# Layer 1 of a graph network: a hardware loop of ten rounds of six blocks against 64 blocks written out

**Profiler page.** The page is one execution under the profiler, slowest core; times in us unless marked ns, Lnnn a source line. Parts: engine busy times, 40 slices in busy tenths (PEclk is TensorE's granted clock), DMA queues, the critical chain, the costliest instruction groups (busy, mean ns, idle before and its releaser), DMA issues. The chain is left out here.

```text
span 3291.8 us, 58821 instructions
## 1 busy us (share of the span) xinstructions
PE 3107.8 (94%) x21252; PEld 2687.2 (82%) x21252; DVE 2454.5 (75%) x3391; ACT 2147.7 (65%) x2225; POOL 1638.6 (50%) x758
## 2 busy tenths in 40 slices
PE   0799999999999999999999799999999999999998
PEld 0688888888888888888889688888888888888887
DVE  7999999999999999999996865544455544555444
ACT  5898989898989898988896544444343444444443
POOL 4898989898989898989894000000000000000000
PEclk9999999999999999999999899999999999999999
DMA  6898889897889888888894865555655555555553
GB/s 231 223 232 217 238 218 238 221 236 210 241 219 233 220 231 222 225 224 236 222 238 106 289 222 194 196 193 197 205 202 195 201 195 200 196 193 196 193 197 122
DMA packets 532636, 696.95 MB, mean 212 GB/s; under 512 B 416688, under 2 KB 466288, under 8 KB 466288
## 3 DMA queue, kind: packets, MB, share of 16 engines
q1 hardware_dynamic: 532336, 692.97, 71.8%
HBM read 575.28 MB, written 16.94 MB: 180 GB/s over the span
## 5 line engine op out<-in xcount | busy, mean ns | idle before, releaser
L332 POOL TENSOR_TENSOR logits<-logits,scores 128x2048 f32<-128x2048 f32 x256 | 1178.0, 4603 | 157.8 <-ACT logits L368 157.8
L879 DVE TENSOR_TENSOR edges_lo<-edges,edges_hi 128x1024 fp32r<-128x1024 f32 x512 | 627.6, 1226 | 689.2 <-ACT edges_hi L802 688.7
L802 ACT ACTIVATE edges_hi<-edges 128x1024 fp32r<-128x1024 f32 x512 | 542.8, 1061 | 844.9 <-PE a_acc L985 821.1
L594 PE MATMUL acc<-x_parts,pe_hi 128*128 128x256 f16 x5120 | 865.0, 275 | 19.0 <-issue 19.0
L979 PE MATMUL a_acc<-edges_hi,support 128*128 128x512 f32 x2048 | 800.7, 391 | 19.5 <-DVE support L871 19.5
L982 PE MATMUL a_acc<-edges_lo,support 128*128 128x512 f32 x2048 | 797.4, 389 | 0.0
L985 PE MATMUL a_acc<-edges_hi,support 128*128 128x512 f32 x2048 | 797.3, 389 | 0.0
L594 PE MATMUL acc<-x_parts,pe_lo 128*128 128x256 f16 x2560 | 703.4, 275 | 0.0
L771 POOL MEMSET passed<- 128x1 f16 x240 | 24.8, 103 | 1289.4 <-DMA edges<-in_adj_turned 1289.4
L464 DVE TENSOR_SCALAR absent<-logits 128x2048 f32<-128x2048 f32 x256 | 586.4, 2291 | 45.1 <-issue 44.4
L472 DVE CUSTOM_DVE_ANT_0 logits<-logits,absent 128x2048 f32<-128x2048 f32 x256 | 584.5, 2283 | 0.2
(11 more groups left out here) (80 smaller groups left out, 2378.2 us busy)
## 6 DMA issues: line engine op xcount, KB each, us to landing
logits<-in_adj SPq DMA_DIRECT2D x256, 1024.0 KB, 5.5
edges<-in_adj_turned SPq DMA_DIRECT2D x256, 1024.0 KB, 4.8
y_rows<-y SPq DMA_DIRECT2D x64, 130.0 KB, 2.7
y_in<-y_rows SPq DMA_DIRECT2D x16, 520.0 KB, 3.8
x_again<-y_rows SPq DMA_DIRECT2D x16, 520.0 KB, 5.8
logits<-in_x SPq DMA_DIRECT2D x4, 2048.0 KB, 16.8
y<-in_x SPq DMA_DIRECT2D x64, 128.0 KB, 2.3
out<-y SPq DMA_DIRECT2D x16, 512.0 KB, 3.0
```

The costliest lines, as they stand in the source:

```text
L332: pool.tensor_tensor(chunk(o + 1, k, 2), chunk(o, k, 2), scores[:, k * GROUP:(k + 2) * GROUP], ALU.mult).then_inc(scaled, 1)
L594: mm = pe.matmul(acc[off % 2][:, 0:D], weights[:, tile], x_parts[:, j, part, :], start=(j == 0 and weights is hi and part == 0), stop=(j = ...
L802: act.activation(high[:, k % RING, :], edges[:, c % PLACES, k % 2 * GROUP:(k % 2 + 1) * GROUP], ACT.Copy).then_inc(hi_ready, 1)
L879: dve.tensor_tensor(low[:, k % RING, :], edges[:, k // 2 % PLACES, k % 2 * GROUP:(k % 2 + 1) * GROUP], high[:, k % RING, :].bitcast(F32), ...
```

**Timings so far.**

| | us |
|---|---|
| median of three runs | 3297.41 |
| lowest and highest | 3288.11, 3300.95 |
| the profiled execution | 3293.6 |
| its span, first to last instruction | 3291.8 |
| PE busy | 3107.8 |
| DVE busy | 2454.5 |
| ACT busy | 2147.7 |
| POOL busy | 1638.6 |

**Reference program.**

```python
# layer 1 of the kernel (the reference's layer 0)
scores = x @ H_v                                   # 8192
logits = where(adj != 0, adj * scores[None, :], lowest)
weights = softmax(logits, axis=1), 0 where adj == 0
x = layernorm(x + weights @ x)
# layer 2 of the kernel (the reference's layer 1)
A = adj + eye;  d = sum(A, axis=1) ** -0.5
x = layernorm(x + relu((d[:, None] * A * d[None, :]) @ (x @ W.T)))
```

**Modification.** In layer 1's `periods` the three parts become one Python loop over all periods, with `r` = 0 and the number of the period as a constant. Each engine's program then holds every block, no instruction of layer 1 reads a register for a wait's value or an address, and there is no jump back. `does`, `ahead` and `static_below`, which knew the first and last blocks already, are as before. Neither the order in which an engine issues its work nor a buffer, a semaphore, or anything in layer 2 differs.

```diff
         def periods(eng, period):
-            for t in (-3, -2, -1, 0):
-                period(0, t, t)
-            with eng.Fori(0, 10) as r:
-                for off in range(1, 1 + UNROLL):
-                    period(r, off, None)
-            for t in (61, 62, 63, 64):
+            for t in range(-3, NB + 1):
                 period(0, t, t)
```

**Estimate beforehand.** DVE was taken to bound layer 1, losing time at nine jumps back. The profiled 3293.6 us minus 47.5, with register work and fetches at 0, gave 3246.1; with a little of the median, 3247 us, range 3235 to 3263.

**Outcome.** The kernel now needs 1.3% less time.

The changed kernel takes 3251.8 us in the median of four runs (3251.3 to 3252.6), beside 3296.1 us before. The ratio is 0.9873, with a 95% interval of 0.9861 to 0.9885. The profiled execution took 3251.71 us with a span of 3249.9, that is 41.9 us less than before. The forecast was 3247 us. The first row is the page's busy line, to be held against the earlier trace rows: the instructions are the same in number, and what went is nearly all idle time. PE's busy time is 17 us less too.

What follows compares the result with a forecast made beforehand.

Steps and rivals of the forecast that it cites:

- What bounds layer 1 and where it loses time: Layer 1: DVE has least room, 25.68 us busy in 26; it loses 44.4 us in nine "issue" waits at round boundaries.
- Removed, 47.5 us: Layer 1's loop: nine jumps back go, 42.5 us by `mark` distances plus 5.1 for the first boundary; 47.5 taken.
- The pauses lie side by side, DVE's the longest: First round boundary: DVE idle 5.1 us, PE 1.8, ACT waiting 2.9 at most; their prices may not be added.
- Register arithmetic: Waits and addresses in layer 1's blocks: gain taken as 0, about 2 us possible, upper bound 19 us.
- the order of the queues and the waits stays the same: Layer 1's queues: nothing moved, same order, waits, DMAs and semaphore counts, nothing behind a new wait on SP or POOL.
- Fetches in sequence: Layer 1's sixty written-out blocks: fetching the added code in sequence costs 0, as rounds already fetch without "issue" waits.
- rival 2: Written-out code stalls at fetch crossings: 3438 us by PE's queue, 3314 us by DVE's 13 pieces; chance 0.03.
- As many packets as before: Instruction queues q14 and q8 in layer 1: they move about as many packets as before the change.
- No "issue" wait on DVE, PE or its weight loads: Sign in the changed kernel's profile: none of these shows an "issue" wait in layer 1.
- Granted clock 1.00 in layer 1: PE's clock: 1.00 all through layer 1, where it averaged 0.62 between 304 and 308 us after a boundary.
- first product of layer 2 at 1783 us: Start of layer 2: its first matmul at about 1783 us in place of 1830.6, layer 2 the same length.
- Rival 3: Another engine had caught up in the pauses and now sets layer 1's pace: about 3262 us; chance 0.06.

Runs made afterwards that it cites:

- PE's order: The changed kernel with the two waits of PE's `turn` in the other order, lo_ready first: 3247.9 us, ratio to before 0.9862.

**Why the prediction held, and where it missed.**

- *What bounds layer 1 and where it loses time.* Right. DVE's nine pauses were the jumps, and they went.
- *Removed, 47.5 us.* Right as far as it goes: twelve blocks a round remove five jumps and 22.7 us, 4.5 each where the sum has 5.3, and in the changed kernel no long "issue" wait is left on DVE or in PE's products. From DVE's first `mark` to its 253rd, the first of the last block, the trace has 1687.8 us before and 1645.2 after, 42.6 less.
- *The pauses lie side by side, DVE's the longest.* Right in the main, by the kernels with DVE alone written out and DVE alone in a loop. They overlap, but not fully: 25.1 and 36.7 us of boundary time are together more than 47.5, and each is less.
- *Register arithmetic, "I take 0", between 0 and 19 us gained.* This term missed, in sign too: the change from registers to constants cost 0.063 us a block, 3.8 us in 60 blocks. DVE did get quicker, by 0.04 us a block or 2.4 us, close to the "about 2 us" called possible, but ACT's and PE's late waits moved off the instruction that they guard. The prediction said that the order of the queues and the waits stays the same. In the source they do; in the built program they don't.
- *Fetches in sequence, priced at 0.* Nearly: four blocks are longer by 0.3 us or so, 1.1 us in all (26.38, 26.25 less 0.14 made good, 26.30 and 26.37 us), three of them with the short "issue" waits above. A packet of q14 starts within a microsecond of the end of each of these three waits (at 320.8, 604.0 and 1596.7 us), so crossings are the likely cause; no run tested it. If they are, rival 2 is real but tiny: it had priced DVE's crossings at 68 us. Together, 47.6 - 3.8 - 1.1 = 42.7.
- *As many packets as before.* Wrong: 99 became 54 on q14, 128 became 110 on q8. The jumps fetched more than the written-out code does.
- *No "issue" wait on DVE, PE or its weight loads.* Missed in name: the weight loads have sixty, up to 1.1 us long, which are the wait for DVE's low part, and DVE has three short ones.
- *Granted clock 1.00 in layer 1, first product of layer 2 at 1783 us.* The clock as said; the product at 1787.9, by the same 4.9 us.
- *Rival 3, another engine sets the pace.* Its sign came, in small: blocks of over 26.0 us, and DVE waits for ACT once a block. But its cause didn't: no engine had been catching up in the pauses, and turning two waits round takes the slip away.

What stays open: why DVE's pause is 4.9 us when all engines jump, 3.1 when it alone does and 2.7 in an idle chip. More fetches at one time and busier DMA engines would fit, but no run varied that alone. PE's pause of 2 us was not taken apart either.

**What to carry to other kernels.**

On DVE and ACT a hardware loop's jump is nearly free while its body is held, and costs microseconds when it isn't. PE paused too, up to 2.8 us, but where its limit lies was not looked for. Look for "issue" waits whose count is the number of rounds less one; count the instructions of the body on the engine that sets the pace, and either write it out or shorten and place it. When waits become constants, look again at which of two waits the instruction carries, and name the one that comes last in time first.

**What the runs showed of the hardware.**

DVE and ACT fetch code in pieces of 128 instructions (8192 bytes) and hold the last few. On DVE a body that touches three pieces jumps back in 0.2 us, one that touches four in 2.7 to 3.3. ACT, tried by size only, jumps back at once at 268 instructions and in 2.1 to 2.5 us at 388. I had counted on a pause at every far jump, not on a step: four instructions' difference in place make 3 us there, and 64 make 22 us in the whole kernel. A wait in an instruction of its own ahead of the one that needs it costs some 0.06 us more than one that the instruction carries: 0.28 against 0.22 us in ACT's copies, and 0.06 us a block by PE's order.
